# A recommendation tower on one core: all lookup groups as pairs, and another order of matmuls between the gram halves

## What was changed

The first two tables become one pair, so there are six groups in place of seven. The first pair's ids come in one DMA of 512 KB, its tables in halves of 4 chunks, and ScalarE casts them in pieces of 2 chunks; VectorE's low parts are all of 2 chunks, and each follows its two one-hots. The small load of row numbers goes to ScalarE's queue. The warm-up has 34 transposes in place of 38. In the later part of TensorE's program, turns, dense matmuls and layer 3 change places around the gram halves; ScalarE's order there stays. What the cut diff leaves out is renumbering: the lookups, turns and ScalarE's copies of the middle keep their pairing, with group numbers one lower.

```diff
-LOOK_GROUPS = [(0,), (1,), (2, 3), (4, 5), (6, 7), (8, 9), (10, 11)]
+LOOK_GROUPS = [(0, 1), (2, 3), (4, 5), (6, 7), (8, 9), (10, 11)]
-WARM_UP = 38
+WARM_UP = 34
+HALF_TABLE = CHUNKS // 2
+PIECE = 2
...
+            def load_first_half_tables(h):
+                a, b = h * HALF_TABLE, h * HALF_TABLE + HALF_TABLE
+                for i in LOOK_GROUPS[0]:
+                    r = i * min(ROWS)
+                    sp.dma_start(table_sb[0][:, i, a:b],
+                                 stacked[r:r + LOADED_PARTS * CHUNKS, :].rearrange("(p c) d -> p c d", c=CHUNKS)[:, a:b])\
+                      .then_inc(s_first_tables[h], 16)
+
             sp.dma_start(ids_all[:], ids).then_inc(s_ids, 16)
-            sp.dma_start(row_ids_sb[:], row_ids).then_inc(s_row_ids, 16)
-            load_tables(0)
+            load_first_half_tables(0)
+            load_first_half_tables(1)
             load_ids(1)
             load_tables(1)
-            load_ids(2)
-            load_tables(2)
             sp.dma_start(dense_rows[:], dense.rearrange("(j p) d -> p j d", p=TILE)).then_inc(s_dense, 16)
-            for g in range(3, NGROUPS):
+            for g in range(2, NGROUPS):
...
-            def look_high_first(g):
...
             def look_high(g, c):
 
                 n, first = CHUNKS * g + c, first_sample(g)
+                if g == 0 and c % PIECE == 0:
+                    pe.wait_ge(s_high, high_pieces(g, c + 1))
                 pe.wait_ge(s_onehot, n + 1)
...
+            def layer1_dense_last(a, b):
+
+                pe.wait_ge(s_h1, LAST if b == CHUNKS1 else LAST - 1)
+                for c in range(a, b):
+                    pe.matmul(layer1_out(LAST, c), w1_sb[:, SLABS, c * 128:c * 128 + 128],
+                              dense_t[:, LAST * TILE:LAST * TILE + TILE], start=True, stop=False)
...
-            look_high_first(0)
-            look(1, 0, 8)
+            look(0, 0, 8)
             turn_dense()
...
             turn(2, 0)
-            turn(2, 1)
             pe.wait_ge(s_w1, 16 * K1)
             pe.wait_ge(s_kept_act, KEPT_TILE1)
             layer1_dense(0)
             gram_half(1, 0)
+            turn(2, 1)
             layer1_dense(1)
...
             layer2(0, 0, 2)
             gram_half(2, 0)
             layer1_pairs(1, 0, 2)
+            layer3(0)
+            layer1_dense(2)
             gram_half(2, 1)
             layer1_pairs(1, 2, 4)
-            layer3(0)
             turn(3, 0)
-            layer1_dense(2)
             layer2(1, 0, 2)
             turn(3, 1)
+            layer3(1)
+            layer1_pairs(2, 0, 2)
             turn(3, 2)
-            layer1_pairs(2, 0, 2)
             turn(3, 3)
-            layer3(1)
             gram_half(LAST, 0)
             layer1_pairs(2, 2, 4)
+            layer1_dense_last(0, 3)
             gram_half(LAST, 1)
-            layer1_dense(LAST)
+            layer1_dense_last(3, 4)
             layer2(2, 0, 2)
             layers_last()
...
             act.dma_start(to, source).then_inc(s_lookup_ids[0], 16)
+            act.dma_start(row_ids_sb[:], row_ids).then_inc(s_row_ids, 16)
...
+            def split_high_first():
+                for c in range(0, CHUNKS, PIECE):
+                    act.wait_ge(s_first_tables[c // HALF_TABLE], 16 * len(LOOK_GROUPS[0]))
+                    act.copy(high_place(0)[:, :, c:c + PIECE], table_place(0)[:, :, c:c + PIECE]).then_inc(s_high, 1)
...
-                e = c + low_chunks(g)
-                if c == 0:
-                    dve.wait_ge(s_high, g + 1)
+                e = c + PIECE
+                if g == 0 or c == 0:
+                    dve.wait_ge(s_high, high_pieces(g, e))
...
-            for c in range(CHUNKS):
-                one_hot(0, c)
-            for c in range(0, CHUNKS, low_chunks(0)):
-                split_low(0, c)
-            for g in range(1, NGROUPS):
+            for g in range(NGROUPS):
...
                 for c in range(CHUNKS):
                     one_hot(g, c)
-                    if (c + 1) % low_chunks(g) == 0:
-                        split_low(g, c + 1 - low_chunks(g))
+                    if (c + 1) % PIECE == 0:
+                        split_low(g, c + 1 - PIECE)
```

More of the change, by code:

```diff
@@ L104, with high_pieces @@
 assert NSETS == -(-len(FIRST_TABLES) // SET)
-W1_SPACING, W1_FROM, W2_FROM = 2, CHUNKS * 4 + 4, CHUNKS * 5 + 6
-FIRST_PAIR_GROUPS = 2
+W1_SPACING, W1_FROM, W2_FROM = 2, CHUNKS * 3 + 4, CHUNKS * 4 + 6
+PLACES = 2
 def tables_before(g):
     return sum(len(members) for members in LOOK_GROUPS[:g])
-def low_chunks(g):
-    return CHUNKS // 2 if len(LOOK_GROUPS[g]) == 1 else CHUNKS // 4
+def high_pieces(g, c=CHUNKS):
+    return -(-c // PIECE) if g == 0 else CHUNKS // PIECE + g
 def low_pieces(g, c=CHUNKS):
-    return sum(CHUNKS // low_chunks(e) for e in range(g)) + -(-c // low_chunks(g))
+    return CHUNKS // PIECE * g + -(-c // PIECE)
 def place(i):
@@ L217, in build @@
         s_row_ids = sem("s_row_ids")
+        s_first_tables = [sem(f"s_first_tables{h}") for h in range(2)]
         s_table = [sem(f"s_table{p}") for p in range(NGROUPS)]
@@ L264, in load_ids @@
             def load_ids(g):
-                if g > FIRST_PAIR_GROUPS:
+                if g >= PLACES:
                     sp.wait_ge(s_onehot, CHUNKS * (g - 1))
@@ L271, in load_tables @@
             def load_tables(g):
-                if g > FIRST_PAIR_GROUPS + 1:
+                if g >= TABLE_RING:
                     sp.wait_ge(s_low, low_pieces(g - 3))
@@ L337, in turn @@
                 last.then_inc(s_turned, 1)
-            def look_high_first(g):
-                i = LOOK_GROUPS[g][0]
-                slot, at = place(i)
-                pe.wait_ge(s_high, g + 1)
-                for c in range(CHUNKS):
[L345 to L353, removed]
             def look_ready(g):
-                if g > FIRST_PAIR_GROUPS:
+                if g >= PLACES:
                     pe.wait_ge(s_kept_act, tables_before(g - 1))
-                pe.wait_ge(s_high, g + 1)
+                if g > 0:
+                    pe.wait_ge(s_high, high_pieces(g))
             def look_high(g, c):
                 n, first = CHUNKS * g + c, first_sample(g)
+                if g == 0 and c % PIECE == 0:
+                    pe.wait_ge(s_high, high_pieces(g, c + 1))
                 pe.wait_ge(s_onehot, n + 1)
@@ L403, in layer1_dense @@
                 if t >= 2:
-                    pe.wait_ge(s_h1, t if t == LAST else t - 1)
+                    pe.wait_ge(s_h1, t - 1)
                 for c in range(CHUNKS1):
                     pe.matmul(layer1_out(t, c), w1_sb[:, SLABS, c * 128:c * 128 + 128],
-                              dense_t[:, t * TILE:t * TILE + TILE], start=(c == 0 or t == LAST), stop=False)
+                              dense_t[:, t * TILE:t * TILE + TILE], start=(c == 0), stop=False)
+            def layer1_dense_last(a, b):
[3 more added lines that the diff above has]
+                              dense_t[:, LAST * TILE:LAST * TILE + TILE], start=True, stop=False)
             def layer1_pairs(t, a, b):
@@ L469, in _ @@
                 pe.transpose(turned[1][:, j % SET, :], identity[:], identity[:])
-            look_high_first(0)
-            look(1, 0, 8)
+            look(0, 0, 8)
             turn_dense()
+            look(1, 0, 4)
+            turn(0, 0)
+            look(1, 4, 8)
+            turn(0, 1)
             look(2, 0, 4)
-            turn(0, 0)
+            turn(0, 2)
             look(2, 4, 8)
[L477 to L480, removed]
             turn(0, 3)
-            look(4, 0, 8)
+            look(3, 0, 8)
             turn(1, 0)
-            look(5, 0, 4)
+            look(4, 0, 4)
             turn(1, 1)
-            look(5, 4, 8)
+            look(4, 4, 8)
             turn(1, 2)
@@ L610, in relu2 @@
                 last.then_inc(s_h2, 1)
-            split_high(0)
+            split_high_first()
             split_high(1)
+            take_kept(0)
+            take_dense()
             split_high(2)
-            take_kept(0)
+            take_set(0, 0)
             take_kept(1)
-            take_dense()
+            take_set(0, 1)
             split_high(3)
-            take_set(0, 0)
+            take_set(0, 2)
             take_kept(2)
-            take_set(0, 1)
+            take_set(0, 3)
             split_high(4)
-            take_set(0, 2)
             take_kept(3)
-            take_set(0, 3)
             split_high(5)
-            take_kept(4)
-            split_high(6)
             take_set(1, 0)
             take_set(1, 1)
-            take_kept(5, 0, TILE)
-            take_kept(5, TILE, BATCH)
+            take_kept(4, 0, TILE)
+            take_kept(4, TILE, BATCH)
             take_set(1, 2)
@@ L635, in _ @@
             act.wait_ge(s_pairs_init, 1)
-            take_kept(6, TILE, 2 * TILE)
+            take_kept(5, TILE, 2 * TILE)
             move_pairs(0)
@@ L639, in _ @@
             take_set(2, 1)
-            take_kept(6, 2 * TILE, BATCH)
+            take_kept(5, 2 * TILE, BATCH)
```

## The computation

```python
e = jnp.stack([tbl_0[ids[:, 0]], tbl_1[ids[:, 1]], ...], axis=1)      # (512, 26, 128)
T = jnp.concatenate([r_dense[:, None, :], e], axis=1)                 # (512, 27, 128)
Z = jnp.einsum('bnd,bmd->bnm', T, T)
z = Z[:, iu0, iu1]                                                    # 351 pairs, n < m
h = jnp.concatenate([z, r_dense], axis=1)
h = jnp.maximum(h @ W_top1 + b_top1, 0.0)                             # 479 -> 512
h = jnp.maximum(h @ W_top2 + b_top2, 0.0)                             # 512 -> 256
y = h @ W_top3                                                        # 256 -> 1
```

## The kernel as it stood

| | before |
|---|---|
| median of 3 runs | 103.99 us (103.57 to 104.86) |
| the profiled execution's own time | 103.57 us |
| its span in the profile | 101.7 us |
| TensorE busy (matmuls) | 95.5 us, 94% |
| VectorE busy | 64.9 us, 64% |
| ScalarE busy | 60.4 us, 59% |
| GpSimd busy | 59.5 us, 58% |
| DMA between 5 and 10 us | 397 GB/s |
| chain that ended last | TensorE 81%, ScalarE 8%, VectorE 6% |

### Profiler output for the unedited kernel

One profiled execution on the slowest core, in us unless ns is written; L12 is line 12 of the kernel. 1 busy time (PEld: TensorE's weight loads), 2 busy tenths in 40 slices (PEclk: granted clock), 3 DMA queues, 4 the chain that ended last, 5 costly groups with the idle time before them and its releaser, 6 DMA issues.

```text
span 101.7 us, 3484 instructions
## 1 busy us (share of the span) xinstructions
PE 95.5 (94%) x1524; PEld 82.9 (81%) x1524; DVE 64.9 (64%) x148; ACT 60.4 (59%) x103; POOL 59.5 (58%) x64
## 2 busy tenths in 40 slices
PE   4999999999999999999999999999979799979991
PEld 4998768888888888888897988889868797869880
DVE  2099999999999999999990833055308200765201
ACT  5034089994998992992832099129604956368330
POOL 2087787777777777777887777777777700000000
PEclk9999999999999999999999999999999999999999
DMA  1999999957948948973712112211212100000000
GB/s 48 203 370 424 371 377 383 393 131 258 391 121 227 374 155 237 305 235 93 229 56 60 52 55 56 60 52 56 60 52 58 52 26 0 6 6 0 6 0 1
DMA packets 6947, 15.35 MB, mean 151 GB/s; under 512 B 2035, under 2 KB 3059, under 8 KB 6932
## 3 DMA queue, kind: packets, MB, share of 16 engines
q1 hardware_dynamic: 4932, 11.06, 30.9%
q0 software_dynamic: 1856, 3.80, 12.9%
q10 hardware_dynamic: 144, 0.26, 1.3%
HBM read 15.12 MB, written 0.00 MB: 149 GB/s over the span
## 4 chain that ended last, share of the span: by engine, by line
PE 81%; ACT 8%; DVE 6%; issue 3%; POOL 0%; POOLq 0%; ACTq 0%
PE kept_ps L375 18%; PE kept_ps L367 18%; PE gram L395 11%; PE turned L469 7%; PE kept_ps L432 6%; PE turned L336 5%; PE kept_ps L419 4%; ACT pairs L541 4%; PE kept_ps L408 3%; DVE onehot L678 3%; ACT vectors L579 2%; PE kept_ps L347 2%; PE kept_ps L450 2%; PE turned L450 1%; ACT table_sb L601 1%
## 5 line engine op out<-in xcount | busy, mean ns | idle before, releaser
L318 POOL DMA_INDIRECT rows<-table,ids_all x58 | 58.8, 1013 | 20.8 <-issue 17.1
L678 DVE TENSOR_SCALAR onehot<-ids_sb,row_ids_sb 125x1024 fp32r<-125x1024 int32 (+2 forms) x56 | 34.5, 661 | 3.8 <-DMA ids_sb<-lookup_ids 3.6
L367 PE MATMUL kept_ps<-onehot,high 125*128 125x512 f32 (+1 forms) x88 | 27.8, 390 | 0.0
L375 PE MATMUL kept_ps<-onehot,low 125*128 125x512 f32 (+1 forms) x88 | 27.2, 382 | 0.1
L375 PEld LDWEIGHTS kept_ps<-onehot,low 125*128 125x128 f32 x88 | 16.4, 188 | 3.5 <-DVE low L686 0.7
L367 PEld LDWEIGHTS kept_ps<-onehot,high 125*128 125x128 f32 x88 | 15.7, 188 | 2.3
L696 DVE COPY table_sb<-gram 128x192 f32<-128x192 f32 x8 | 2.9, 356 | 23.1 <-PE gram L395 23.1
L579 ACT COPY vectors<-turned 128x512 f32<-128x512 f32 (+1 forms) x16 | 15.6, 1034 | 2.8 <-PE turned L336 2.8
L568 ACT COPY vectors<-kept_ps 128x512 f32<-128x512 f32 (+3 forms) x16 | 12.7, 907 | 7.7 <-PE kept_ps L375 7.7
L559 ACT CAST high<-table_sb 125x2048 fp32r<-125x2048 f32 (+1 forms) x7 | 11.8, 1689 | 8.3 <-DMA table_sb<-stacked 8.3
L686 DVE TENSOR_TENSOR low<-table_sb,high 125x512 fp32r<-125x512 f32 x24 | 16.2, 680 | 0.0
(11 more groups left out here) (47 smaller groups left out, 57.6 us busy)
## 6 DMA issues: line engine op xcount, KB each, us to landing
table_sb<-stacked SPq DMA_DIRECT2D x12, 512.0 KB, 6.7
ids_sb<-lookup_ids SPq DMA_DIRECT2D x5, 512.0 KB, 4.7
w_sb<-w SPq DMA_DIRECT2D x4, 256.0 KB, 4.4
rows<-table,ids_all POOLq DMA_INDIRECT x58, 3.8
w_sb<-w SPq DMA_DIRECT2D x1, 512.0 KB, 3.6
ids_sb<-lookup_ids ACTq DMA_DIRECT2D x1, 256.0 KB, 4.5
ids_sb<-lookup_ids SPq DMA_DIRECT2D x1, 256.0 KB, 5.4
dense_rows<-dense SPq DMA_DIRECT2D x1, 256.0 KB, 8.7
```

The costliest lines, as they stand in the source:

```text
L318: pool.indirect_dma_start(rows[:, t % ROW_TILES, g, :], None, tables[tile_tables(t)[g]], bass.IndirectOffsetOnAxis(ids_all[:, first_id + g ...
L367: pe.matmul(bank(i)[:, first:], high[slot][:, at, c, :], onehot[:, n % ONEHOT_RING, j, first:], start=(c == 0), stop=False)
L375: last = pe.matmul(bank(i)[:, first:], low[slot][:, at, c, :], onehot[:, n % ONEHOT_RING, j, first:], start=False, stop=(c == CHUNKS - 1))
L678: dve.tensor_scalar(onehot[:, chunk % ONEHOT_RING, 0:n, first:], ids_sb[slot][0:TABLE_PARTS, at:at + n, first:], row_ids_sb[:, c:c + 1], N ...
```

## On the chip

The edit cost 4.1% of the run time.

| | before | after |
|---|---|---|
| median | 104.08 us (103.15 to 104.95) | 108.69 us (107.17 to 110.59) |
| ratio | 1 | 1.041, 95% interval 1.036 to 1.046 |
| the profiled execution's own time | 103.57 us | 109.78 us |
| its span | 101.7 us | 108.0 us |

Slower by 4%, where 104.1 us was forecast. Of the twelve runs of the changed kernel eight had a mean granted clock of 0.98 (median 109.08 us) and four of 1.00 (107.88 us); the profiled run is one of the former, and its difference to the one before, 6.3 us of span, is larger than the 4.6 us between the medians.

What follows compares the result with a forecast made beforehand. VectorE was taken to pace the start, with the change acting only at the kernel's two ends. From 103.99 us, -0.5 + 0.15 + 1.2 - 0.55 = +0.3, less a little for TensorE's order, gave 104.1 us, range 102.7 to 105.3.

Steps and rivals of the forecast that it cites:

- -0.5 for the start: Start: VectorE begins near 6.0 us and sets the pace; the first two tables end about 0.5 us earlier than 16.38.
- +0.15: Second gram half of tile 2: starts 0.75 us later behind two pieces, but loses its 0.60 us stall; plus 0.15.
- +1.2: Tile 3's turns 2 and 3 follow two layer-1 columns of 1.50 us, breaking ScalarE's copies by a wait; plus 1.2.
- -0.55 for the split of the last tile's dense matmuls: Last tile: three of four dense matmuls move ahead of ScalarE's relu; 0.85 us leaves the path, 0.3 returns.
- a little later if the first cast holds it up: Start: a caveat that VectorE might begin slightly after 6.0 us because of the first cast; no size given.
- the doubled ids, priced at 0.7 us: Start: the first ids grow from 256 to 512 KB; the other 256 KB cost an estimated 0.7 us at 397 GB/s.
- 6.0, 7.7 and six matmuls at 0.23 us: Start: VectorE's beginning, four steps and the matmuls that follow, said to end the first two tables near 15.6 to 16.1.
- charged 0.3 us for it: Last tile: ScalarE's last pair moves then bind and take back 0.3 us of the 0.85 us off the path.
- Clearly slower only if VectorE begins near 7.5 us and the stalls stay: Slower case: ids and half tables moved side by side delay VectorE and the stalls stay; 106.3 us, chance of slower 0.08.

## Review

### Why the prediction was wrong

The kernel became 4.1% slower (108.69 us against 104.08), forecast was no change. The main cause is the new order of TensorE's late program: with the old order put back and the new start kept the kernel took 104.94 us, so the order makes 3.75 of the 4.6 us. In that order two placements lose most. Turns 2 and 3 of the last tile stand behind layer 3 of tile 1 and half of layer 1 of tile 2, and ScalarE, which is to copy what they turn, runs dry: put back alone, 107.60 us; put back on top of the other placement, 1.4 us (107.68 to 106.26). And layer 3 of tile 0 and the dense matmuls of tile 2, moved between the gram halves of tile 2, leave TensorE with nothing to do while ScalarE moves the pairs, and in eight of twelve runs its clock then falls: put back alone, 107.68 us. Both back: 106.26 us. Turn 1 of tile 2 back as well: 105.62 us.

The forecast added -0.5 for the start, +0.15 and +1.2 for these two placements and -0.55 for the split of the last tile's dense matmuls. Between the two profiles these pieces came out at +0.25, +0.92, +1.72 and +0.55 us; three that the sum did not have, the clock, the first gram half and turn 1 of tile 2, added 1.38, 0.86 and 0.61. The profiled run is one in which the clock fell.

Point by point:

- *The start saves 0.5 us, since VectorE begins near 6.0 us and sets the pace.* Wrong by a wait that was waved off as "a little later if the first cast holds it up". VectorE began at 5.95 us, but the half tables landed so late that the first cast began at 7.74 and VectorE stood for 1.02 us. The first two tables ended at 16.38 us with the start alone, exactly as before, and at 16.63 in the changed kernel. The first step of a pipeline needs all its inputs; the sum took the time of one of them. That 5.95 us came true is luck: the doubled ids, priced at 0.7 us, landed 0.1 us later than before (4.6 us behind their issue, then 4.5), and the wait that ended last was that for the row numbers, which the change had put behind them. The sum was also misadded: 6.0, 7.7 and six matmuls at 0.23 us make 15.1 us, not 15.6 to 16.1; what the 0.5 to 1.0 us between them stands for is not said.
- *The second gram half of tile 2 starts 0.75 us later and wins back its stall of 0.60: plus 0.15.* The term was mis-sized by half: layer 3 and the dense matmuls take 0.53 + 1.09 = 1.62 us in the chain. The stall did go, and of the delay with which layer 2 of tile 1 starts, 0.92 us arose here (from 1.53 to 2.45 us against the kernel before). But the pieces alone do not make it: with them put back the stall was 1.58 us, not 0.60, and from layer 2 of tile 0 to layer 2 of tile 1 it took 13.31 us, against 12.75 in the changed kernel and 11.83 before. With the new start, most of what this placement loses stands in the clock: among runs at full clock putting it back gains 0.55 us (107.88 to 107.33), where the medians of all runs differ by 1.0.
- *What the sum did not have: the clock.* Those pieces had filled the wait for ScalarE behind that half. Without them TensorE idles 2.09 us (0.5 before), the granted clock falls from 1.00 to 0.50, and layer 2 takes 3.45 us where it took 2.06. With 16 idle transposes in the wait the clock stayed at 1.00 in all four runs and layer 2, in the profiled one, at 2.05 us; the median fell by 0.7 us, to 107.97, that of the four runs of the changed kernel whose clock did not fall (107.88). So the clock is a part of the loss, not the main one.
- *The turns behind layer 1 cost 1.2 us.* Right in mechanism, too small in size: from the end of layer 2 to the last gram it took 3.10 us before and 4.82 after, 1.72 us. With the turns ahead again it was 3.11. The clock is not in this: with the other placement put back alone and the clock at 1.00 it was 4.79.
- *The split of the last tile's dense matmuls saves 0.55 us.* It saves nothing. Three columns take 0.67 us ahead of the last gram half, the stall of 0.5 us in that half stays (0.51 after, 0.49 before), and ScalarE's last pair moves, which start from that half, then hold TensorE 0.90 us. From the last tile's first gram half to the last layers it took 7.96 us before and 8.51 after; with the new start it took 8.15 us without the split and 8.14 with it, all else of the late order put back. The forecast had seen that the moves would bind, and charged 0.3 us for it.
- *Turn 1 of tile 2* had no term at all. It had filled a wait for ScalarE's copies, and in its new place it is plain added work: 0.6 us between the runs with and without it.
- *Clearly slower only if VectorE begins near 7.5 us and the stalls stay.* It began at 5.95 us, and the stall in tile 2 went; the kernel became slower by the late order, which the forecast had only as small terms.

Not settled: why the start alone costs 0.8 us. In its profile, of a run of 106.20 us, less than 0.1 us is lost up to layer 2 of tile 0; then comes a break of 0.23 us in the layer-1 matmuls ahead of the second gram half of tile 2, and in that half a stall of 1.58 us in place of 0.60. What sets that stall's length was not isolated. Nor is the stall of 0.64 us in the first gram half explained, which some profiled runs have and others don't.

The clock, as the rows of two stretches of the changed kernel show it (us; busy time and count of TensorE, its weight loads, VectorE, ScalarE and GpSimd; granted clock, DMA share, GB/s): TensorE does nothing from 81 to 83 us, and in the layer 2 behind that the granted clock is 0.50, 1.2 of 2.4 GHz.

```profile
81.00:83.00 2.00, 0.00 (x0) 0.00 (x0) 1.04 (x5) 1.93 (x7) 0.38 (x1) 1.00 0.12 39
...
84.50:85.50 1.00, 1.00 (x7) 1.00 (x6) 0.00 (x0) 0.00 (x0) 0.00 (x0) 0.50 0.00 0
```

The Trainium skill, "TensorE: Matmul & The Clock Gate", section "What's actually happening", says of this clock that "the default state is throttled, and activity releases the throttle". The trace agrees: the clock halved behind the idle 2.09 us, and did not in the kernel that had transposes in their place. How often it falls is less sharp: in eight of twelve runs of the changed kernel; with the turns put back, in four of five, and in the fifth it stayed at 1.00 through a wait of 2.3 us; and with the start changed alone, in one of ten, behind the stall of 1.58 us.

### What to carry to other kernels

A piece of work in an engine's program is also the filler of the wait behind it. Before moving it forward to separate two things, ask what the engine will do in the place that it leaves, and which other engine is fed from the place that it takes; here both placements were paid on the way TensorE, ScalarE, TensorE. And a producer of another engine's next input (a turn for ScalarE's copy) goes ahead of work that only TensorE needs.

### What the runs showed of the hardware

The stalls in the gram halves, in which TensorE waits for nothing that the profile shows, come at a fixed count of its instructions rather than at a fixed time or matmul of the program. With the changed start and the old order 123 records of the second gram half of tile 2 run ahead of the stall and 5 behind it:

```profile
74.46 1.78 PE L392 MATMUL gram<-vectors 128*32 128x27 f32 x123
77.81 0.26 PE L392 MATMUL gram<-vectors 128*32 128x27 f32 x5 [1.58 <-issue]
```

In the kernel with 12 more records ahead of that half (the dense matmuls and layer 3) and transposes in the wait behind it, the break came after 111 records, 123 - 12, with 17 left. In the kernel before, whose warm-up has four transposes more, it came with 8 left in place of 5, one record off from those four. Counted from the start of the span, 1,105 or 1,106 matmul records (the count in brackets) ran before it, in the kernel before up to 75.90 us (first row) and up to 77.00 in the kernel of which only the start and the split dense matmuls are changed (second row):

```profile
0.00:75.90 75.90, 73.45 (x1106) 1.00 0.60 197
```

```profile
0.00:77.00 77.00, 73.03 (x1105) 1.00 0.61 195
```

Its length was 0.60 us in the kernel before and 1.58 to 1.89 in the four kernels that have the changed start and nothing longer between those gram halves; of the three profiles with the longer matmuls there, one has a break of 0.38 us and two show none. The kernel of the second row has such breaks behind 343, 977, 1,105 and 1,358 records (0.39, 0.29, 1.89 and 0.14 us), 634, 128 and 253 apart, each within one of a multiple of 127. That fits a supply of instructions that arrives in equal portions and that short matmuls outrun, but no run took the supply away, so it stays a reading. It also says what the longer matmuls between the gram halves do buy: up to 1.58 us of stall, at the price of 1.62 us of work moved ahead.
